# A gated cross-attention and mixture-of-experts kernel: the weights' squares become TensorE products, rows are scaled on GpSimd, and the lists ahead of the experts are laid out anew

## The chip, the cores and the metric

The kernel runs on one core of a Trainium2 chip. A core has five engines that work at the same time and wait for each other by semaphores: TensorE (matrix products, PE in the profile, its weight loads PEld), VectorE (DVE), ScalarE (ACT), GpSimd (POOL) and SyncE (SP, which only issues transfers here). The metric is the device time of one execution in microseconds; less is better.

## What is computed

Four batches of 512 rows with 512 columns go through a gated cross-attention and then through a gated mixture of eight experts:

```
x = x + tanh(g_xattn[0]) * xattn(layernorm(x), ctx_2048)
x = x + tanh(g_ffn[0])   * moe(layernorm(x), Wg, w1, w2)

xattn(x, w): xq = each row's blocks of 128 scaled to amax 448, rounded to float8, scaled back
             wq = each 128x128 block of w scaled to amax 448, rounded to float8, scaled back
             einsum('emk,enk->emn', xq, wq)
moe(x):      probs = softmax(x @ Wg); the two best experts of each row, 640 rows at most per expert
             relu(rows @ w1[e]) @ w2[e], weighted by probs, added back to the rows
```

There are 2048 rows; w1[e] is 512 x 2048 and w2[e] 2048 x 512, all float32.

## The kernel before

Everything ahead of the experts runs once, batch by batch (`b` from 0 to 3, four tiles of 128 rows each, `m`). For each batch the rows' mean and variance are taken (`row_stats`, `row_root`), the rows are centred (`centre`, on ScalarE), their blocks of 128 columns get a scale (`row_scales`), are multiplied by it (`up`), rounded by adding and subtracting a large number that depends on the magnitude (`row_mag` on ScalarE, `round_rows` on VectorE, two halves of a batch), and multiplied back (`down`). The context takes the same way: `context_top`, `context_most`, `context_scales`, `context_up`, `context_mag`, `round_context`, `context_down`. TensorE turns the rows (`turn_x`), multiplies them with the context (`attend`), VectorE adds the product to the rows and takes their statistics (`residual`), and the second norm and the router follow (`norm_var`, `root`, `norm_scale`, `normalise`, `turn_norm`, `copy_norm`, `router`, `keep_logits`). Normalised rows are split into a high half (`halve`) and a low half (`low_rows`) of 16 bits and stored. At the end each row's experts are chosen (`choose`), places are counted (`place`, `first_places`), and the first expert's rows are found by one-hot products (`first_onehots`, `find_rows`); VectorE writes the list of their indices (`first_rows`), GpSimd gathers the rows by it (`gather_x`), TensorE turns them (`turn_slots`) and ScalarE copies them (`first_columns`). Then the loop over experts begins.

Beside that, the first expert's weights need a scale. ScalarE squares both weights (`square`, eight instructions), TensorE sums over the partitions (`sums`), ScalarE takes a root (`norm_root`), VectorE makes a power of two of it (`first_norm`, `first_scale`). With the scale, ScalarE writes the high half of the first weight (`split_w1`) and VectorE the low half (`low_w1`). The low halves stand behind the row list in VectorE's list.

The order on each engine is written out by hand as one list per engine, with a wait inside each step; an engine runs its list strictly in order. GpSimd holds the constants, `context_up` of batches 1 to 3, `context_down` of all four and `low_rows` of batches 0 to 2, then the gathers. The `up` and `down` of the rows are ScalarE's, one instruction for each 128x128 block (line 898); VectorE has `context_up(0)` and `low_rows(3)`. `need(eng, sem, value)` is a wait that falls away at zero, `prep.step` an instruction followed by a wait for its end.

A part of the first split's memory, `w1_split`, serves as room for other tiles until the split is written: `xqT`, `x_mag`, `c_mag` and the unread output of the squares lie in it.

The expert loop holds the products of w1 (line 843 in its first use here, `expert`) and w2 (line 773), and loads the next expert's weights (`load_w1`, `load_w2` on SyncE), the first of them behind the turning of the fifth slot.

## Time and profile before

| | us |
|---|---|
| median of 3 runs (lowest to highest) | 887.35 (886.32 to 888.68) |
| the profiled execution | 887.14 |
| its span, first to last instruction | 885.5 |
| TensorE busy in the span | 810.2 (91%) |
| VectorE busy | 607.0 (69%) |
| ScalarE busy | 365.8 (41%) |
| GpSimd busy | 236.2 (27%) |

All rows shown come from the profiled execution; times in them count from the start of its span. The busy shares are means over the whole span, and the part ahead of the experts, about a fifth of it, has other limits than the rest, so that stretch has to be read by itself. The granted clock of TensorE is given as a share of its higher level.

### The profile page before, as it was taken

What the parts mean: (1) busy time and instruction counts of PE and PEld (TensorE: products, weight loads), DVE (VectorE), ACT (ScalarE), POOL (GpSimd) and SP (SyncE); (2) the same over time, 40 slices, a digit from 0 to 9 for tenths busy, and PEclk for the clock granted to TensorE, in tenths of its full rate; (3) what the DMA queues carried; (4) which work ended last, traced back from release to release, by engine and by line L of the source; (5) the groups of instructions that cost most, each with busy time, mean ns of one, the idle gap of its engine ahead of it and who ended that gap; (6) DMA issues with size and microseconds to landing.
All of it is one profiled execution on the core that took longest, in us unless ns stands there. A gap on an engine that the chain in (4) does not pass through costs nothing.

```text
span 885.5 us, 12028 instructions
## 1 busy us (share of the span) xinstructions
PE 810.2 (91%) x4249; PEld 387.6 (44%) x4250; DVE 607.0 (69%) x988; ACT 365.8 (41%) x587; POOL 236.2 (27%) x208
## 2 busy tenths in 40 slices
PE   0288989679999999999999999999999999999996
PEld 0134558434444444444444444444444444444442
DVE  6999868857485777678678567856785677565430
ACT  4798996434133441444043404340434143314310
POOL 2232332765343023303320322023202320232010
PEclk9999996599999999999999999999999999999998
DMA  8600724474295329425742564256435743412000
GB/s 306 266 0 1 276 105 183 140 238 96 60 230 194 124 86 285 138 95 153 247 154 95 130 226 154 95 123 232 144 105 105 249 133 119 111 44 72 1 25 24
DMA packets 79305, 123.16 MB, mean 139 GB/s; under 512 B 43406, under 2 KB 43422, under 8 KB 75184
## 3 DMA queue, kind: packets, MB, share of 16 engines
q1 hardware_dynamic: 68080, 93.33, 32.9%
q0 software_dynamic: 10912, 29.50, 11.5%
q8 instruction: 15, 0.25, 0.1%
q14 instruction: 10, 0.08, 0.0%
q10 hardware_dynamic: 288, 0.00, 0.0%
HBM read 96.52 MB, written 18.95 MB: 130 GB/s over the span
## 4 chain that ended last, share of the span: by engine, by line
PE 79%; DVE 11%; ACT 4%; issue 3%; DMA 2%; POOL 1%; SPq 0%; POOLq 0%; DVEq 0%; ACTq 0%
PE mm L843 37%; PE mm L773 36%; PE mm L813 2%; ACT region L898 1%; PE mm L752 1%; DVE region L1212 1%; DVE region L1223 1%; DMA w_stage<-in_ctx 1%; DVE region L1254 1%; DVE region L1250 1%; PE mm L553 1%; PE mm L581 1%; DVE region L1272 1%; DVE bn L1276 1%; DMA region<-x_split,row_next 1%
## 5 line engine op out<-in xcount | busy, mean ns | idle before, releaser
L843 PE MATMUL mm<-region,w_split 128*128 128x512 f16 x1536 | 334.7, 380 | 6.6 <-issue 3.4
L773 PE MATMUL mm<-region 128*128 128x512 f16 x1536 | 335.8, 379 | 0.0
L843 PEld LDWEIGHTS mm<-region,w_split 128*128 128x128 f16 x1536 | 150.3, 98 | 189.6 <-issue 8.1
L773 PEld LDWEIGHTS mm<-region 128*128 128x128 f16 x1536 | 148.9, 98 | 181.7 <-issue 4.0
L1128 ACT ACTIVATE region<-mm 128x512 f16<-128x512 f32 x128 | 76.5, 598 | 317.1 <-PE mm L843 311.1
L1553 DVE SCALAR_TENSOR_TENSOR region<-mm,region 128x512 f16<-128x512 f32 x128 | 88.5, 692 | 107.6 <-ACT region L1128 100.9
L479 POOL DMA_INDIRECT out<-region,back_now x40 | 64.0, 1599 | 172.6 <-DVE region L1566 143.1
L1556 DVE SCALAR_TENSOR_TENSOR region<-w_stage,w_scale,region 128x512 f16<-128x512 f32 x128 | 96.2, 752 | 0.0
L1131 ACT ACTIVATE region<-w_stage,w_scale 128x512 f16<-128x512 f32 x128 | 91.4, 714 | 0.0
L1341 DVE TENSOR_REDUCE top<-w_stage 128x1 f32<-128x512 f32 x112 | 76.0, 679 | 3.1 <-DMA w_stage<-in_L_ffn_w 3.1
L1350 DVE SCALAR_TENSOR_TENSOR w_split<-w_stage,w_scale,w_split 128x2048 f16<-128x2048 f32 x32 | 73.7, 2349 | 1.7 <-DVE region L1582 1.7
L1566 DVE SCALAR_TENSOR_TENSOR region<-mm,gate_now,region 128x512 f32<-128x512 f32 x32 | 24.0, 749 | 67.7 <-PE mm L773 67.6
L466 POOL DMA_INDIRECT region<-x_split,row_next x40 | 41.9, 1048 | 103.5 <-issue 89.9
L1345 DVE TENSOR_REDUCE top<-w_stage 128x1 f32<-128x2048 f32 x28 | 62.6, 2276 | 0.0
L456 POOL PARTITION_ALL_REDUCE peak_all<-peak x14 | 5.1, 362 | 213.3 <-DVE peak L1321 213.2
L883 ACT ACTIVATE w_split<-w_stage,w_scale 128x2048 f16<-128x2048 f32 x32 | 61.6, 1994 | 0.0
L1139 ACT ACTIVATE region<-mm 128x512 f16<-128x512 f32 x32 | 19.2, 599 | 99.7 <-PE mm L752 59.8
L1571 DVE SCALAR_TENSOR_TENSOR region<-mm,region 128x512 f16<-128x512 f32 x32 | 22.1, 691 | 48.0 <-ACT region L1139 42.0
L472 POOL DMA_INDIRECT region<-out,row_next x40 | 42.9, 1072 | 30.0 <-DMA out<-region,back_now 18.9
L898 ACT ACTIVATE region<-region 128x128 f32<-128x128 f32 x128 | 39.0, 395 | 4.4 <-DVE region L1217 4.3
L497 POOL DMA_INDIRECT lists<-notes,goals x32 | 32.6, 1019 | 17.3 <-PE mm L843 9.3
L529 PE MATMUL xT_ps<-region 128*16 128x128 f32 x4 | 1.4, 351 | 25.4 <-POOL marks L409 15.0
(195 smaller groups left out, 595.8 us busy)
## 6 DMA issues: line engine op xcount, KB each, us to landing
w_stage<-in_L_ffn_w SPq DMA_DIRECT2D x64, 1024.0 KB, 5.2
x_split<-region SPq DMA_DIRECT2D x8, 512.0 KB, 3.5
out<-region SPq DMA_DIRECT2D x4, 1024.0 KB, 7.5
region<-in_x SPq DMA_DIRECT2D x3, 1024.0 KB, 13.9
w_stage<-in_ctx SPq DMA_DIRECT2D x2, 1024.0 KB, 10.4
region<-in_ctx SPq DMA_DIRECT2D x2, 1024.0 KB, 14.3
region<-in_x SPq DMA_DIRECT2D x4, 256.0 KB, 5.4
region<-x_split,row_next POOLq DMA_INDIRECT x40
```

The costliest lines, as they stand in the source:

```text
L479: pool.indirect_dma_start(out_rows, bass.IndirectOffsetOnAxis(ap=back_now[:, s:s + 1], axis=0), acc[:, s, :], None, bounds_check=S - 1, oo ...
L773: mm = pe.matmul(mm2[s % 2][:, :], hidden[:, hh, f, s * P:(s + 1) * P], w2_split[:, wh, f, :], start=(f == 0 and hh + wh == 0), stop=(f == ...
L843: mm = pe.matmul(products(f), w1_split[:, wh, k, f * P:(f + 1) * P], xT[:, xh * KD + k, 0:WIDE], start=(k == 0 and wh + xh == 0), stop=(k ...
L883: nc.scalar.activation(w1_split[:, 0, k, :], w1_stage[:, k, :], ACT.Copy, scale=w_scale[:, 0:1]).then_inc(q["w1_hi"], 1)
L898: last = nc.scalar.activation(xq[b % 2][:, j * P:(j + 1) * P], xq[b % 2][:, j * P:(j + 1) * P], ACT.Copy, scale=scales[:, b, j:j + 1])
L1128: nc.scalar.activation(hidden[:, 0, f, 0:WIDE], products(f), ACT.Relu).then_inc(q["hidden_hi"], 1)
L1131: nc.scalar.activation(w2_split[:, 0, f, :], w2_stage[:, f, :], ACT.Copy, scale=w_scale[:, 1:2]).then_inc(q["w2_hi"], 1)
L1341: return V.tensor_reduce(top1[:, i:i + 1], part, X, ALU.max, apply_absolute_value=True)
L1345: return V.tensor_reduce(top2[:, k:k + 1], w2_stage[:, WF * k:WF * (k + 1), :].rearrange("p f d -> p (f d)"), X, ALU.max, apply_absolute_v ...
L1350: V.scalar_tensor_tensor(w1_split[:, 1, k, :], w1_stage[:, k, :], w_scale[:, 0:1], w1_split[:, 0, k, :], ALU.mult, ALU.subtract).then_inc( ...
L1553: V.scalar_tensor_tensor(hidden[:, 1, f, 0:WIDE], products(f), 0.0, hidden[:, 0, f, 0:WIDE], ALU.max, ALU.subtract).then_inc(q["hidden_don ...
L1556: V.scalar_tensor_tensor(w2_split[:, 1, f, :], w2_stage[:, f, :], w_scale[:, 1:2], w2_split[:, 0, f, :], ALU.mult, ALU.subtract).then_inc( ...
```

## The change

The computation stays, but for the first weights' scale, which is taken from a sum of products of their upper 16 bits and by halving the exponent of that sum instead of by a root.

- The squares: `gram` multiplies each 128 columns of a weight by themselves, in 16-bit form, into one 128x128 sum; VectorE sums its diagonal (`first_norm`), TensorE spreads the sum over the partitions (`sums`), and `first_scale` halves the exponent by a shift. `square` and `norm_root` go.
- Rows on GpSimd: `rows_up` of batches 1 to 3 in halves and `rows_down` of all batches in tiles. In exchange ScalarE has `context_up(3)`, `context_down(1)` and `context_down(3)`; GpSimd has `context_up` of 0 to 2, `context_down` of 0 and 2, and `low_rows` of all four batches in halves. VectorE has none of these.
- Smaller formulas: the variance's epsilon goes into the root on ScalarE, the inverse root takes four steps for five, the scales of rows and context some steps less.
- Rooms: `xqT`, `x_mag` and `c_mag` move up within `w1_split`, so that `split_w1(0,0)` and `(0,1)` need no wait, while `split_w1(0,2..3)` and `low_w1` get one.
- Transfers: the first batch's rows come as one transfer instead of four; GpSimd's two transfers (gate weights, zeros) follow the constants.
- The lists of all engines ahead of the experts are new. `low_w1` is spread among the earlier steps, `powers` and `places` follow `first_rows`, and `find_gates` follows the turning of the slots on TensorE.

```diff
-        xqT = [room(0, 8), xqT_odd]
-        x_mag = room(8, 4, BF16)
-        unread = room(28, 4, BF16)
-        c_mag = [room(12, 4, BF16), room(16, 4, BF16)]
+        xqT = [room(8, 8), xqT_odd]
+        x_mag = room(20, 4, BF16)
+        c_mag = [room(24, 4, BF16), room(28, 4, BF16)]
...
+            def rows_up(b, h):
                 pool.wait_ge(q["x_up_ready"], b + 1)
+                half = xq[b % 2][:, 2 * h * D:(2 * h + 2) * D].rearrange("p (j n) -> p j n", n=P)
+                scales = x_up[:, b, 2 * h * KD:(2 * h + 2) * KD].unsqueeze(2).broadcast_to([P, 2 * KD, P])
+                nc.gpsimd.tensor_tensor(half, half, scales, ALU.mult).then_inc(x_upped[b], 1)
+
+            def rows_down(b, ms):
+                for m in ms:
+                    pool.wait_ge(q["x_rounded"], 2 * b + m // 2 + 1)
+                    tile = xq[b % 2][:, m * D:(m + 1) * D].rearrange("p (j n) -> p j n", n=P)
+                    scales = x_deq[:, b, m * KD:(m + 1) * KD].unsqueeze(2).broadcast_to([P, KD, P])
+                    nc.gpsimd.tensor_tensor(tile, tile, scales, ALU.mult).then_inc(xq_ready[b], 1)
...
+            def gram(j, k):
+                pe.wait_ge((w1_in, w2_in)[j][k], 16)
+                need(pe, q["sums_read"], j)
+                data = (w1_stage[:, k, :], w2_stage[:, WF * k:WF * (k + 1), :].rearrange("p f d -> p (f d)"))[j]
+                tops = data.bitcast(BF16).rearrange("p (c t) -> p c t", t=2)[:, :, 1]
+                for c in range(NF):
+                    piece = tops[:, c * P:(c + 1) * P]
+                    mm = pe.matmul(gram_ps, piece, piece, start=(k == 0 and c == 0), stop=(k == KD - 1 and c == NF - 1),
+                                   skip_group_check=True)
+                mm.then_inc(q["grammed"], 1)
...
+            def inverse_root(var, twice_root, work, result):
+                prep.step(V.reciprocal(work, twice_root))
+                prep.step(V.scalar_tensor_tensor(work, var, EPS, work, ALU.add, ALU.mult))
+                prep.step(V.scalar_tensor_tensor(work, twice_root, 0.25, work, ALU.mult, ALU.add))
+                prep.step(V.reciprocal(result, work))
...
-                prep.step(V.tensor_scalar(x_safe, x_top, ACT_EPS, None, ALU.max))
-                V.tensor_scalar(x_deq[:, b, :], x_safe, -1.0 / FP8_MAX, None, ALU.mult)
-                prep.step(V.reciprocal(x_top, x_safe))
+                prep.step(V.scalar_tensor_tensor(x_deq[:, b, :], x_top, ACT_EPS, unit448[:, :], ALU.max, ALU.mult))
+                prep.step(V.reciprocal(x_top, x_deq[:, b, :]))
```

The new lists of VectorE and GpSimd, in order, in short form:

```
VectorE: row_stats(0) context_top(0) row_root(0) context_most(0) row_scales(0) context_scales(0) row_stats(1)
 context_top(1) round_rows(0,0) round_context(0) context_most(1) round_rows(0,1) row_root(1) context_scales(1)
 row_scales(1) context_top(2) residual(0,[0]) round_context(1) residual(0,[1]) round_rows(1,0) context_most(2)
 residual(0,[2,3]) round_rows(1,1) norm_var(0) residual(1,[0]) norm_scale(0) row_stats(2) context_scales(2)
 residual(1,[1]) row_root(2) first_norm(0) row_scales(2) context_top(3) first_scale(0) context_most(3)
 round_rows(2,0) context_scales(3) round_context(2) residual(1,[2,3]) norm_var(1) row_stats(3) norm_scale(1)
 round_rows(2,1) row_root(3) row_scales(3) residual(2,[0,1]) round_context(3) round_rows(3,0) round_rows(3,1)
 residual(2,[2,3]) norm_var(2) low_w1(0,0) residual(3,[0]) first_norm(1) norm_scale(2) choose(0) residual(3,[1])
 low_w1(0,1) residual(3,[2]) norm_var(3) residual(3,[3]) norm_var(4) norm_scale(3) norm_scale(4) low_w1(0,2)
 low_w1(0,3) first_scale(1) first_places(0) choose(1) first_onehots(0,8) first_places(1) choose(2)
 first_onehots(8,11) first_places(2) first_onehots(11,16) first_rows powers places gates notes_of_rows list_loads
 first_gates
GpSimd: constants context_up(0) rows_down(0,[0,1]) context_down(0) rows_down(0,[2]) context_up(1) rows_down(0,[3])
 rows_up(1,0) rows_up(1,1) rows_down(1,all) context_up(2) rows_up(2,0) rows_up(2,1) rows_down(2,[0,1])
 context_down(2) low_rows(0,0) low_rows(0,1) rows_down(2,[2,3]) rows_up(3,0) rows_up(3,1) rows_down(3,all)
 low_rows(1..3, both halves) gather_x(0)
```

## Rows read from the trace of the kernel before

**Rows 1.** Windows: stretch, length; busy of PE, PEld, DVE, ACT, POOL; clock; DMA

```profile
11.28:157.35 146.07, 105.56 (x512) 66.11 (x512) 126.30 (x265) 121.39 (x245) 40.49 (x20) 0.93 0.41 156
103.30:139.15 35.85, 33.53 (x165) 21.58 (x164) 23.16 (x53) 33.75 (x59) 13.27 (x4) 1.00 0.32 118
195.32:842.00 646.68, 643.14 (x3376) 291.79 (x3377) 442.62 (x651) 224.02 (x315) 160.18 (x146) 1.00 0.46 137
```

**Rows 2.** The chain of waits, 0 to 230 us: start, length, what

```profile
89.39 2.50 ACT region L898 x9
...
170.74 9.26 PE mm L843 x36
```

**Rows 3.** Waits of VectorE, 100 to 158 us: total, times, longest

```profile
DVE std_b L1180 <- ACT std_b L960: 5.3, 3, 4.8
DVE region L1272 <- PE mm L553: 5.1, 3, 2.4
```

**Rows 4.** Groups by line, ScalarE, 0 to 206 us: count, busy us, mean ns

```profile
L898 ACT ACTIVATE region<-region 128x128 f32<-128x128 f32 x128 | 39.0, 395 | 4.4 <-DVE region L1217 4.3
...
L947 ACT ACTIVATE w_split<-w_stage 128x2048 bf16<-128x2048 f32 x8 | 15.3, 1917 | 0.1
```

**Rows 5.** Timeline of TensorE, 159 to 171 us: start, length, line, count

```profile
159.55 1.90 PE L622 MATMUL marks_ps<-marks,region 128*128 128x2 f16 x55 [2.74 <-DVE marks L1419]
...
167.96 1.03 PE L632 MATMUL mm<-ident,region 128*128 128x128 f16 x8 [0.77 <-DMA region<-x_split,row_next]
```

**Rows 6.** Groups by line and shape, VectorE, 11.2 to 157.4 us

```profile
L1272 DVE SCALAR_TENSOR_TENSOR region<-mm,tanhs,region 128x512 f32<-128x512 f32 x16 | 12.0, 749 | 5.3 <-PE mm L553 5.1
...
L1212 DVE TENSOR_REDUCE region<-region 128x16 f32<-128x2048 f32 x4 | 9.1, 2281 | 0.1
...
L1242 DVE TENSOR_TENSOR w_stage<-w_stage,region 128x2048 f32<-128x2048 f32 x1 | 2.3, 2272 | 0.0
L1284 DVE TENSOR_SCALAR var_eps<-mv 128x4 f32<-128x4 f32 x3 | 2.1, 699 | 0.1
```

**Rows 7.** Groups by line, GpSimd, 0 to 140 us (three more scalings alike)

```profile
L414 POOL TENSOR_TENSOR region<-region 128x2048 f32<-128x2048 f32 x4 | 14.4, 3612 | 36.6 <-DVE region L1238 19.3 <-DVE region L1254 17.4
L438 POOL TENSOR_TENSOR region<-region 128x2048 f16<-128x2048 f32 x3 | 12.7, 4233 | 18.0 <-ACT region L982 18.0
```

**Rows 8.** Timeline of GpSimd and VectorE, two stretches

```profile
112.70 3.61 POOL L414 TENSOR_TENSOR region<-region 128x2048 f32<-128x2048 f32 x1 [7.91 <-DVE region L1254]
...
114.58 1.76 DVE L1284 TENSOR_SCALAR var_eps<-mv 128x4 f32<-128x4 f32 x1
...
134.28 4.08 POOL L438 TENSOR_TENSOR region<-region 128x2048 f16<-128x2048 f32 x1 [9.18 <-ACT region L982]
...
137.34 0.15 DVE L1284 TENSOR_SCALAR var_eps<-mv 128x1 f32<-128x1 f32 x1
...
137.96 0.42 DVE L1181 TENSOR_TENSOR std_b<-var_eps,std_b 128x1 f32<-128x1 f32 x1
```

**Rows 9.** Timeline of VectorE and GpSimd from 162.3 us

```profile
162.35 9.13 DVE L1350 SCALAR_TENSOR_TENSOR w_split<-w_stage,w_scale,w_split 128x2048 f16<-128x2048 f32 x4
...
162.51 3.01 POOL L466 DMA_INDIRECT region<-x_split,row_next  x1 [0.30 <-issue]
```

**Rows 10.** Timeline of VectorE and GpSimd at 100 us

```profile
99.62 1.23 DVE L1254 SCALAR_TENSOR_TENSOR region<-w_split,region 128x1024 f32<-128x1024 bf16 x1
...
100.26 4.53 POOL L438 TENSOR_TENSOR region<-region 128x2048 f16<-128x2048 f32 x1 [4.15 <-ACT region L982]
```

**Rows 11.** Timeline of VectorE and GpSimd, 176 to 179 us

```profile
176.09 0.75 DVE L1556 SCALAR_TENSOR_TENSOR region<-w_stage,w_scale,region 128x512 f16<-128x512 f32 x1
...
176.37 1.37 POOL L497 DMA_INDIRECT lists<-notes,goals  x1 [0.30 <-issue]
178.05 1.00 POOL L497 DMA_INDIRECT lists<-notes,goals  x1 [0.31 <-issue]
```

**Rows 12.** Timeline of VectorE, 179 us

```profile
179.91 0.69 DVE L1341 TENSOR_REDUCE top<-w_stage 128x1 f32<-128x512 f32 x1 [3.06 <-DMA w_stage<-in_L_ffn_w]
```

More of the change, by code:

```diff
@@ L442, in _, with low_rows @@
+            def low_rows(b, h):
+                half = slice(2 * h, 2 * h + 2)
+                pool.wait_ge(q["xn_hi"], 2 * b + h + 1)
+                nc.gpsimd.tensor_tensor(xn_split[:, half, 1, :], xn[:, half, :], xn_split[:, half, 0, :],
+                                        ALU.subtract).then_inc(split_ready[b], 1)
+            context_up(0)
+            rows_down(0, [0, 1])
+            context_down(0)
+            rows_down(0, [2])
             context_up(1)
-            context_down(0)
+            rows_down(0, [3])
@@ L444, in _ @@
+            rows_up(1, 0)
+            rows_up(1, 1)
+            rows_down(1, range(MT))
             context_up(2)
-            context_down(1)
+            rows_up(2, 0)
+            rows_up(2, 1)
+            rows_down(2, [0, 1])
             context_down(2)
-            context_up(3)
-            low_rows(0)
-            context_down(3)
-            low_rows(1)
-            low_rows(2)
+            low_rows(0, 0)
+            low_rows(0, 1)
+            rows_down(2, [2, 3])
+            rows_up(3, 0)
@@ L453, in weight_peak @@
+            rows_up(3, 1)
+            rows_down(3, range(MT))
+            low_rows(1, 0)
+            low_rows(1, 1)
+            low_rows(2, 0)
+            low_rows(2, 1)
+            low_rows(3, 0)
+            low_rows(3, 1)
             def weight_peak(j, n):
@@ new lines, in _ @@
+            context_mag(2)
+            halve(0, 0)
+            copy_norm(0, [0, 1])
+            row_mag(2, 0)
+            normalise(0, [3])
+            copy_norm(0, [2])
+            halve(0, 1)
+            split_w1(0, 0)
+            copy_norm(0, [3])
+            split_w1(0, 1)
+            context_up(3)
+            copy_turned(2, [0])
+            root(1)
+            copy_turned(2, [1])
+            row_mag(2, 1)
+            context_mag(3)
+            first_root(3)
+            centre(3)
@@ L1282, in norm_var @@
                     last = V.bn_aggr(mv2[:, i, :], bn2[:, i // MT % 2, i % MT, :])
[L1283 to L1284 removed]
+                last.then_inc(q["var2"], 1)
             def norm_scale(g):
@@ L1458, in _ @@
             row_stats(0)
+            context_top(0)
             row_root(0)
-            context_top(0)
+            context_most(0)
             row_scales(0)
+            context_scales(0)
             row_stats(1)
-            context_most(0)
+            context_top(1)
             round_rows(0, 0)
-            context_scales(0)
-            context_top(1)
+            round_context(0)
+            context_most(1)
             round_rows(0, 1)
-            context_most(1)
-            context_up(0)
@@ L1470, in _ @@
             row_root(1)
             context_scales(1)
+            row_scales(1)
             context_top(2)
-            row_scales(1)
+            residual(0, [0])
+            round_context(1)
+            residual(0, [1])
+            round_rows(1, 0)
             context_most(2)
-            round_context(0)
+            residual(0, [2, 3])
+            round_rows(1, 1)
+            norm_var(0)
+            residual(1, [0])
+            norm_scale(0)
             row_stats(2)
-            round_rows(1, 0)
+            context_scales(2)
@@ L1492, in _ @@
+            norm_var(1)
             row_stats(3)
-            residual(1, [1])
-            norm_scale(0)
-            first_norm(0)
-            context_most(3)
+            norm_scale(1)
+            round_rows(2, 1)
             row_root(3)
             row_scales(3)
-            round_rows(2, 1)
-            context_scales(3)
-            residual(1, [2])
-            residual(1, [3])
-            norm_var(1)
-            first_scale(0)
-            norm_scale(1)
-            round_rows(3, 0)
@@ L1507, in _ @@
-            residual(2, [0])
-            residual(2, [1])
-            residual(2, [2])
-            round_context(3)
-            residual(2, [3])
+            residual(2, [0, 1])
+            round_context(3)
+            round_rows(3, 0)
+            round_rows(3, 1)
+            residual(2, [2, 3])
             norm_var(2)
-            round_rows(3, 1)
+            low_w1(0, 0)
             residual(3, [0])
+            first_norm(1)
             norm_scale(2)
-            first_norm(1)
-            first_scale(1)
+            choose(0)
@@ L1544, in _ @@
[L1544 to L1546 removed]
+            list_loads()
             first_gates()
```

461 lines of the change are left out of this document (181 added, 280 removed).

## The prediction

> **What bounds the kernel now.** I read the stage windows first, then the chain of waits ahead of the experts, then VectorE's waits, the groups by line, and last the timelines of single stretches.
>
> The windows separate two programs [rows 1]. From 195.32 us TensorE is busy 643.14 of 646.68 us: the experts are a TensorE job whose code the diff leaves alone. So the change is worth what it does to the moment of the first expert product, 170.74 us [rows 2], and to the first 25 us behind that.
>
> Ahead of it two engines matter. From 103.30 to 139.15 us ScalarE is busy 33.75 of 35.85 us [rows 1], and the chain runs through its block scalings, as at 89.39 us [rows 2]. VectorE, from the first top of the context (11.28 us) to the row list of the first expert (157.35 us), is busy 126.30 of 146.07 us [rows 1]; of the rest 5.3 us are waits for ScalarE's root and 5.1 us waits for a product that ScalarE's copies had held up [rows 3]; what remains are the short gaps of its own steps. So the reader is to see ScalarE as the bound of one stretch and VectorE, just behind, as the bound of all the others.
>
> **What leaves ScalarE.** The 8 squares (15.3 us) go to TensorE, and of 128 block scalings of 0.395 us busy (39.0 us) 64 stay: 16 of the first batch's rows and 48 of three context steps that come over from GpSimd [rows 4]. It sheds some 35 us; I therefore count both waits of [rows 3] as gone. TensorE takes eight times 16 products of 128x128. The nearest row above is the turning of a slot, 8 products of that size in 1.03 us [rows 5], the nearest below the expert's products of four times the columns, 36 in 9.26 us [rows 2], a quarter of 0.257 us each; so a quarter of a weight costs 1.0 to 2.1 us, all eight 8 to 17 us. TensorE was idle 40.5 us of the window [rows 1], and only the weight's scale waits for them: I charge nothing. Without that cover, 8 to 17 us would stand on the path.
>
> **VectorE's account.** 146.07 less 5.3 and 5.1 leaves 135.7 us occupied. Out go: the context scaling, 2.3 us; the three wide forms of the variance's epsilon, 2.1 us, two of which were really stalls (below), with the two narrow ones about 2.4; the last batch's low rows, two instructions of 1024 elements at the 1.23 us of a rounding of that size, 2.4 us; one of five steps in eight roots at about 0.2 us and a stall of 0.26, 1.9 us; the means and epsilons of the rows, some 1.7; shorter scale formulas, 1.0; powers and places, moved behind the row list, 1.5. Together 13.2 us [rows 6 to 8]. In come the four low parts of the first weight, 9.13 us [rows 9], which stood behind the row list, and about 1.1 us for the diagonal's reading and two more steps per scale. That gives 132.7 us. The start stays at 11.3 us: the rows now land as one transfer and the context's top no longer has the root ahead of it, but the root comes right behind. So with no new wait the row list comes at 11.3 + 132.7 = 144.0 us, 13.35 us earlier.
>
> **What the account leaves out: GpSimd.** Before, GpSimd had ten wide instructions, seven context scalings of 3.61 us and three low halves of 4.23: 38 us [rows 7]. After, it has five context scalings (18.1), three batches of rows up in halves (1.9 each, 11.4), four of rows down in tiles (1.05 each, 16.8) and four low halves in two pieces (2.14 each, 17.1); these are estimates, scaled by elements with a fixed 0.2 us kept. That is 63 us, 55 of them before the last residual.
>
> Rows show that these are not free for VectorE. At 114.58 a tensor_scalar of 4 columns takes 1.76 us and ends where GpSimd's scaling, begun at 112.70, ends; the one-column form at 137.34 takes 0.15 under a GpSimd instruction, yet the tensor_tensor at 137.96, two inputs from SBUF, takes 0.42 and ends with it at 138.38 [rows 8]. The other way round, a low half that met a rounding (two SBUF inputs) took 4.53 us against a mean of 4.23 with that one in it [rows 7, 10], a list transfer issued under such an instruction of the experts took 1.37 us against 1.00 [rows 11], and a gather under the low parts of the weight 3.01 us [rows 9]. So an instruction of VectorE with two SBUF inputs and an instruction of GpSimd exclude each other, the later one waiting for the end of the earlier, and a waiting one gets in between two of the other's. Reduces, bn_stats and residuals (one input from PSUM) are exempt.
>
> The Trainium skill, SBUF — State Buffer, section Who interferes with whom, states the same as a lock held for a whole instruction, and adds that the order of issue decides who waits. By it the sum is the one below.
>
> No row shows a wide instruction of VectorE waiting; that it would not wait is the first rival.
>
> The lists of before put every wide GpSimd instruction under VectorE work of the exempt kinds: behind round_context(0) came row_stats(2), behind context_scales(2) context_top(3). I placed each GpSimd instruction of the new lists behind the VectorE step that releases it. Covered are context_up(0) (row_stats, context_top), rows_up(1) to rows_up(3) (context_top, residuals), most of rows_down(1) and rows_down(3), context_down(2) (two residuals). Not covered, in us of VectorE's standing: a tile of rows_down between the two halves of round_context(0), 1.05, and the next one ahead of context_most(1), 0.75; context_down(0) in front of round_rows(0,1), 3.6; row_root(1), 1.0; row_scales(1), whose reduce of 2.28 [rows 6] covers only part of context_up(1), 1.4, and then rows_down(0,[3]), 1.05; context_most(2), 0.9; row_root(2) under context_up(2), whose 3.61 one residual of about 1.6 covers, 1.95; round_context(2), two tiles, 1.75; norm_scale(1) behind the low rows, 1.25; row_root(3), 2.05; round_context(3) 0.75; round_rows(3,1) 1.05; low_w1(0,0) and (0,1) behind low rows, 2.9; choose(1) behind the last ones, 2.55. Sum 24.0 us. Behind each stalled instruction stands all the rest of VectorE's list, and ScalarE's and TensorE's later steps wait for that.
>
> Row list: 144.0 + 24.0 = 168.0, 10.65 us later than 157.35.
>
> **Behind the row list.** The fourth gather was issued in 3.01 us while the low parts ran [rows 9]; they are gone from there: 2.0 earlier. But find_gates now stands between the last turn and the first product: 80 products, 55 of them in 1.90 us [rows 5], so 2.9 us and up to 4.4 with the pauses seen, of which the 1.75 us from the turn's end (168.99) to 170.74 cover a part: 1.1 to 2.6 later. I take 0.5 earlier in sum. The fifth gather, and so the next weight's loads behind it, come some 3 us sooner, and VectorE waited 3.06 us for those at 179.91 [rows 12]: half of that, 1.5 us, bounds 0 and 3.
>
> **Edits at nothing.** Two ScalarE tanhs instead of one, under the wait for the first rows. The two POOL-queue transfers (gate weights, zeros) moved behind the constants: the router and the list writes need them tens of us later. The second weight's first load follows product 8 as before and still lands ahead of gram(1,0)'s turn. The exchanged rooms let split_w1(0,0) and (0,1) run without a wait and put waits on products 12 and on the roundings in front of the last pieces, which lie later in the lists anyway; cover gone, each would cost its 2 us.
>
> **Sum.** +10.65 - 0.5 - 1.5 = +8.65 us. The profiled execution took 887.14 us (span 885.5 and 1.6 around it), 0.2 under the median of three: 887.14 + 8.65 = 895.8, say **896 us**. Written with the stalls B, the change is B - 15.35: it loses once the uncovered GpSimd time passes 15.35 us.
>
> **Rivals.**
> *Wide instructions pass (faster).* If only what was seen standing stands, short tensor_tensors and tensor_scalars, B is context_most(1) 0.75, row_scales(1) 1.4, context_most(2) 0.9 and choose(1) 2.55 = 5.6: 877.4 us. For it: no row with a wide VectorE instruction waiting. Against: such instructions do hold GpSimd off [rows 9 to 11], and the short form waits. It decides while B stays under 15.35.
> *VectorE goes first (no change).* If a waiting GpSimd instruction can't enter between two neighbouring VectorE instructions, the tiles inside roundings (3.15), context_down(0) (3.6), 1.3 at low_w1 and 2.15 at choose go: B = 13.8, 885.6 us. Against: in the last low parts each gather got in at a boundary [rows 9].
> *TensorE becomes the bound (slower).* With grams at 2.1 us its work would be 17 us more than before; it would show only where VectorE's 24 us of stalls don't give it time; at most 5 us on top: 901.
>
> **Chances and range.** Forecast 0.55, wide instructions pass 0.21, VectorE first 0.18, TensorE 0.06. A measurement of this kernel tells about 0.3% (2.7 us) from no change. Faster: 0.21 and a third of the second rival, 0.27. Same: the rest of it and the lower edge of the forecast, 0.17. Slower 0.56. B from 20 to 30 gives the forecast's own range, 892 to 902; both signs hold weight, so the range reaches to the first rival, 877 to 902.
>
> **What would show it.** Right: short and wide VectorE instructions with two SBUF inputs whose ends coincide with GpSimd's, summing to 15 us or more, ScalarE with idle time between 85 and 140 us, the row list after 160 us. Wrong: roundings of 1.2 and 2.3 us under running GpSimd instructions, the row list near 145 us; or VectorE waiting for TensorE between 85 and 140 us, which would make the grams the cause.

## The result, and the profile after

The changed kernel takes 895.92 us (median of six runs, 895.18 to 896.80), the kernel before 886.84 (six runs, 886.00 to 889.96): a ratio of 1.0096, 95% interval 1.0079 to 1.0114. The forecast was 896.0 us, slower. The number came out; the three terms behind it did not, and their errors nearly cancel. The profiled executions (897.1 and 887.14 us, spans 895.4 and 885.5) differ by 9.9 us, and four moments divide these:

| moment, us | before | after | difference grows by | forecast |
|---|---|---|---|---|
| row list | 157.35 | 163.13 | +5.8 | +10.65 |
| first expert product | 170.74 | 185.48 | +9.0 | -0.5 |
| end of the first expert's first stage | 218.91 | 229.82 | -3.8 | -1.5 with the next |
| end of the span | 885.5 | 895.4 | -1.0 | |

The windows of the kernel after, columns as in [rows 1]: the stretch up to the row list, and the 55 us in which ScalarE had been the bound.

```profile
11.28:163.13 151.85, 119.37 (x640) 80.53 (x640) 144.34 (x242) 91.74 (x165) 79.61 (x46) 0.88 0.40 150
85.00:140.00 55.00, 52.64 (x246) 35.38 (x247) 52.51 (x73) 40.89 (x76) 34.45 (x17) 0.87 0.32 121
```

ScalarE is down from 121.39 to 91.74 us, GpSimd up from 40.49 to 79.61. VectorE, idle for 19.8 us before [rows 1], is now idle for 7.5 of 151.85: nearly nothing makes it wait by a semaphore any more, and yet it is 5.8 us later. The reason stands in the lengths of its instructions. From the timelines of GpSimd and VectorE after (start, length, engine, line), four of the places:

```profile
32.36 4.67 POOL L411 TENSOR_TENSOR w_stage<-w_stage,region 128x2048 f32<-128x2048 f32 x1
...
33.59 4.52 DVE L1211 SCALAR_TENSOR_TENSOR region<-w_split,region 128x1024 f32<-128x1024 bf16 x1
...
43.80 1.04 POOL L432 TENSOR_TENSOR region<-region 128x512 f32<-128x512 f32 x1
...
43.91 0.96 DVE L1167 SCALAR_TENSOR_TENSOR region<-region,unit 128x16 f32<-128x16 f32 x1
...
70.42 3.61 POOL L411 TENSOR_TENSOR region<-region 128x2048 f32<-128x2048 f32 x1 [3.89 <-DVE region L1189]
...
72.01 2.03 DVE L1137 SCALAR_TENSOR_TENSOR std<-mv,std 128x4 f32<-128x4 f32 x1
...
151.81 2.12 POOL L437 TENSOR_TENSOR region<-region 128x1024 f16<-128x1024 f32 x1 [0.75 <-ACT region L977]
...
151.83 2.38 DVE L1329 SCALAR_TENSOR_TENSOR region<-region 128x256 f32<-128x256 f32 x1
```

A rounding half that takes 1.22 us elsewhere takes 4.52 and ends 1.1 us (its own length) after GpSimd's scaling does (37.03); steps of 0.16 to 0.43 us take 0.96, 2.03 and 2.38. Counted as the excess over the same shape undisturbed there are 19 such instructions, 21.3 us together.

Behind the row list, TensorE's timeline after is what [rows 5] are for before: `find_gates` (L647), then the first product (L845). The bracket is the idle time ahead and what ended it.

```profile
172.73 0.82 PE L647 MATMUL marks_ps<-marks,region 128*128 128x2 f16 x24
174.13 0.20 PE L647 MATMUL marks_ps<-marks,region 128*128 128x2 f16 x2 [0.58 <-issue]
174.84 0.16 PE L647 MATMUL marks_ps<-marks,region 128*128 128x2 f16 x1 [0.51 <-issue]
175.57 0.24 PE L647 MATMUL marks_ps<-marks,region 128*128 128x2 f16 x3 [0.57 <-issue]
177.70 0.21 PE L647 MATMUL marks_ps<-marks,region 128*128 128x2 f16 x2 [1.89 <-issue]
179.84 0.16 PE L647 MATMUL marks_ps<-marks,region 128*128 128x2 f16 x1 [1.94 <-issue]
181.25 0.16 PE L647 MATMUL marks_ps<-marks,region 128*128 128x2 f16 x1 [1.25 <-issue]
181.98 0.18 PE L647 MATMUL marks_ps<-marks,region 128*128 128x2 f16 x1 [0.56 <-issue]
184.08 1.35 PE L647 MATMUL marks_ps<-marks,region 128*128 128x2 f16 x45 [1.92 <-issue]
```

In the kernel before, the 55 products of [rows 5] are followed by these, the last ahead of the turns:

```profile
161.94 0.25 PE L622 MATMUL marks_ps<-marks,region 128*128 128x2 f16 x4 [0.48 <-issue]
162.69 0.26 PE L622 MATMUL marks_ps<-marks,region 128*128 128x2 f16 x4 [0.51 <-issue]
163.45 0.59 PE L622 MATMUL marks_ps<-marks,region 128*128 128x2 f16 x17 [0.49 <-issue]
```

After, 24 products run in 0.82 us, the last 45 in 1.35; between them 11 products take over nine microseconds, with eight pauses (9.2 us) that no semaphore ends ("issue"). GpSimd's timeline in the same time: the first and the last of fourteen indirect transfers, 0.3 us apart, and the next one behind its wait:

```profile
164.19 1.19 POOL L480 DMA_INDIRECT region<-x_split,row_next  x1 [3.58 <-issue]
...
180.91 0.98 POOL L511 DMA_INDIRECT lists<-notes,goals  x1 [0.31 <-issue]
191.57 0.98 POOL L511 DMA_INDIRECT lists<-notes,goals  x1 [9.68 <-PE mm L845]
```

TensorE's pauses end two microseconds after GpSimd falls silent. ScalarE is late in the same time. The fourth turn ends on TensorE at 172.9 us, but ScalarE copies it only five microseconds later, behind an idle time for which the bracket names no engine:

```profile
177.79 1.02 ACT L990 ACTIVATE region<-mm 128x1024 f16<-128x1024 f16 x1 [3.97 <-remote]
```

The first product needs this copy, so it could not have come before 178.8 us even without TensorE's pauses.

Then the whole first stage of the expert runs through, 44.3 us against 48.2, where the kernel before has pauses of TensorE in it, one of 1.25 us up to 181.25 and these two:

```profile
191.29 2.76 PE L843 MATMUL mm<-region,w_split 128*128 128x512 f16 x12 [2.10 <-issue]
195.59 23.48 PE L843 MATMUL mm<-region,w_split 128*128 128x512 f16 x108 [1.53 <-DVE region L1553]
```

After, it begins on a slow TensorE: the granted clock is 0.50 (1.2 GHz) in every five microseconds from 145 to 190 us, TensorE being busy 1.87 of the 10 us from 175 to 185, and 1.00 from 195; before it was 1.00 from 175 on.

### The profile page after: what moved, and what is told of

Read it like the earlier page. It is cut to its first block, busy times and chain, and to the rows that moved or that the text cites. A ratio compares the mean times of both kernels' runs of the same rounds, so it can differ in the third digit from the quotient of the medians.

```text
span 895.4 us, 12194 instructions
## 1 busy us (share of the span) xinstructions
PE 825.2 (92%) x4377; PEld 402.2 (45%) x4378; DVE 615.8 (69%) x957; ACT 333.2 (37%) x506; POOL 267.4 (30%) x233
## 4 chain that ended last, share of the span: by engine, by line
PE 76%; DVE 15%; issue 4%; DMA 2%; POOL 1%; POOLq 0%; SPq 0%; DVEq 0%
PE mm L845 37%; PE mm L775 35%; DVE region L1207 2%; PE mm L815 2%; DVE region L1211 2%; DVE bn L1233 1%; PE mm L754 1%; DVE region L1229 1%; DMA w_stage<-in_ctx 1%; DVE w_split L1313 1%; DVE region L1163 1%; DVE bn L1146 1%; DVE w_stage L1211 1%; DMA lists<-notes,goals 1%; DVE region L1175 1%
## 5 line engine op out<-in xcount | busy, mean ns | idle before, releaser
L845 PE MATMUL mm<-region,w_split 128*128 128x512 f16 x1536 | 335.7, 381 | 0.0
L845 PEld LDWEIGHTS mm<-region,w_split 128*128 128x128 f16 x1536 | 150.9, 98 | 183.3 <-issue 3.8
L1313 DVE SCALAR_TENSOR_TENSOR w_split<-w_stage,w_scale,w_split 128x2048 f16<-128x2048 f32 x32 | 76.5, 2429 | 1.7 <-DVE region L1541 1.7
L480 POOL DMA_INDIRECT region<-x_split,row_next x40 | 38.7, 968 | 93.4 <-issue 93.4
L486 POOL DMA_INDIRECT region<-out,row_next x40 | 40.9, 1022 | 29.8 <-DMA out<-region,back_now 18.7
L432 POOL TENSOR_TENSOR region<-region 128x512 f32<-128x512 f32 x16 | 24.3, 1537 | 30.6 <-DVE region L1211 30.6
L556 PE MATMUL mm<-region 128*128 128x128 f32 x64 | 11.9, 317 | 16.4 <-POOL region L432 16.3
```

What stands on the lines that cost most here:

```text
L486: pool.indirect_dma_start(acc[:, s, :], None, out_rows, bass.IndirectOffsetOnAxis(ap=row_next[:, s:s + 1], axis=0)).then_inc(acc_got[s], 16)
L845: mm = pe.matmul(products(f), w1_split[:, wh, k, f * P:(f + 1) * P], xT[:, xh * KD + k, 0:WIDE], start=(k == 0 and wh + xh == 0), stop=(k ...
L1313: V.scalar_tensor_tensor(w1_split[:, 1, k, :], w1_stage[:, k, :], w_scale[:, 0:1], w1_split[:, 0, k, :], ALU.mult, ALU.subtract).then_inc( ...
```

## The experiments

Two theories went in. *Exclusion*, from the prediction: VectorE's long instructions are waits for GpSimd, and these, not TensorE or ScalarE, make the row list late. For the part behind the row list the prediction had none; *transfers* is the first that I formed: TensorE pauses because of what moves at that time. Their rivals stand with the runs. All ratios are against the kernel before on the same chip. "Row list", "first product" and "first stage ends" are moments of the profiled execution in us, `find_gates` is a length. VectorE's first top of the context, which starts the way to the row list, comes anywhere from 10.71 us (gates_first) to 11.98 (after) in kernels that are alike up to there, so differences of about a microsecond between two moments of the table need not come from an edit.

| run | row list | `find_gates`, us | first product | first stage ends | median us | ratio, 95% interval |
|---|---|---|---|---|---|---|
| before | 157.35 | 4.5 | 170.74 | 218.91 | 886.84 | |
| after | 163.13 | 12.7 | 185.48 | 229.82 | 895.92 | 1.0096 (1.0079 to 1.0114) |
| gates_first | 162.03 | 16.1 | 188.50 | 229.95 | 900.33 | 1.0147 (1.0123 to 1.0171) |
| weights_late | 162.90 | 12.6 | 185.02 | 228.25 | 894.63 | 1.0079 (1.0051 to 1.0106) |
| acc_late | 163.11 | 2.3 | 175.01 | 230.35 | 898.18 | 1.0130 (1.0108 to 1.0153) |
| lists_first | 162.12 | 5.5 | 177.42 | 224.85 | 892.85 | 1.0071 (1.0045 to 1.0097) |
| low_back | 161.24 | 2.3 | 173.28 | 221.81 | 888.54 | 1.0020 (1.0004 to 1.0035) |
| low_split | 161.07 | 5.9 | 176.47 | 220.36 | 888.16 | 1.0019 (1.0002 to 1.0036) |
| tiny_scalings | 153.75 | 12.5 | 175.88 | 218.93 | not compared | |
| rows_scalar | 180.00 | 12.6 | 202.24 | 246.18 | 914.70 | 1.0312 (1.0286 to 1.0339) |
| gram_alone | 157.89 | 4.4 | 170.99 | 222.44 | 887.53 | 0.9994 (0.9981 to 1.0007) |
| before_acc_late | 157.31 | 4.4 | 170.65 | 226.20 | 893.16 | 1.0076 (1.0050 to 1.0101) |
| peak_ahead | 157.56 | 4.5 | 170.80 | 220.55 | 883.55 | 0.9946 (0.9923 to 0.9970) |
| paced_lists | 157.60 | 4.5 | 170.80 | 215.70 | 887.09 | 0.9987 (0.9975 to 0.9999) |

### Behind the row list: what holds find_gates up

**gates_first.** The move of `find_gates` undone.

```diff
+            find_gates()
             turn_slots(0, xT_banks[0])
...
             turn_slots(3, xT_banks[1])
-            find_gates()
```

> The changed kernel with find_gates put back ahead of the four turns. In the changed kernel the 80 short products of find_gates begin at 172.73 us and end at 185.43, with nine pauses that the profile puts down to no engine (9.2 us together); the first expert product follows at 185.48. Theory 'transfers': these pauses come because the products run while the gathers' last pieces, the transposing transfer and the next expert's weights fill the DMA engines; ahead of the turns, at about 166.6, they take 2.5 to 4.5 us as before, the first product comes at 175 to 177, and of the 9 us some 3 to 5 are lost again in pauses of the first expert: 888 to 892 us. Rival 'the products themselves': 80 short products at the 0.50 clock, or this piece of code, cost 12 us wherever they stand: first product at 184 or later, 895 us or more.

Neither theory fits. (The expectation counts nine pauses in the kernel after; its rows show eight.) TensorE's timeline in this run:

```profile
165.60 1.47 PE L647 MATMUL marks_ps<-marks,region 128*128 128x2 f16 x49 [3.60 <-DVE marks L1386]
...
170.09 0.28 PE L647 MATMUL marks_ps<-marks,region 128*128 128x2 f16 x5 [1.20 <-issue]
...
181.49 0.17 PE L647 MATMUL marks_ps<-marks,region 128*128 128x2 f16 x1 [1.23 <-issue]
```

49 products run at once, so the products themselves are cheap; then pauses of up to 1.25 us go on until shortly after the last list write that GpSimd issues ahead of its wait (it ends at 180.8), and the turns queue behind them. Where `find_gates` stands isn't the cause; the first stage ends at the same 229.9. The profiled execution took 896.84, the timed ones 900.2 to 901.3; where those lose the rest is in no trace and stays open.

**weights_late.** One wait on SyncE.

```diff
+            sp.wait_ge(q["gates_found"], 1)
             with nc.sync.Fori(0, E - 1) as e:
                 load_w1(e + 1, e * KD)
```

> The changed kernel in which SyncE begins the second expert's weights only when find_gates is done; nothing else moves. Theory 'transfers', narrow form (it is the weights that hold TensorE up): find_gates ends some 6 to 9 us sooner than 185.43, the first product comes at 177 to 180, VectorE then waits up to 5 us for the later weights: 888 to 893 us. Rival (the gathers, the list writes or the transposing transfer hold it up, or nothing of the DMA): find_gates ends at 184 to 186 as in the changed kernel, the weights come up to 8 us later and the time is 896 to 902 us.

The pauses stay (8.8 us): the next expert's weights don't hold TensorE up. They aren't missed either, which the rival had wrong. What is common to the three kernels is that the pauses end 2 us after GpSimd's issuing does. That made the second form of *transfers*: GpSimd's indirect transfers do it.

**acc_late.** GpSimd is silent until the first product is done.

```diff
+            pool.wait_ge(q["mm1_done"], 1)
             gather_acc()
```

> The changed kernel in which GpSimd, after the five gathers of the first expert's rows, waits for the first expert product before it issues the five gathers of the accumulator and the list writes. In the changed kernel and in the three variants of it already run, TensorE's pauses in find_gates end about 2 us after GpSimd's last indirect transfer ahead of its own wait (181.9 and 184.1 us in the changed kernel, 180.8 and 182.9 with find_gates first, 181.7 and 183.8 with late weights), wherever find_gates begins. Theory 'GpSimd's transfers starve TensorE': with the issues gone the pauses after 174 go, find_gates ends at 175 to 177, the first product follows, 8 to 10 us sooner, and the time is 885 to 889 us. Rival 'this stretch of code comes slowly whatever the others do': find_gates ends at 183 to 186 and the time stays at 894 to 897 us.

TensorE, ScalarE and GpSimd in this run:

```profile
172.68 2.32 PE L648 MATMUL marks_ps<-marks,region 128*128 128x2 f16 x80
175.01 14.55 PE L846 MATMUL mm<-region,w_split 128*128 128x512 f16 x60
```

```profile
188.54 0.60 ACT L1085 ACTIVATE region<-mm 128x512 f16<-128x512 f32 x1 [2.92 <-remote]
...
194.95 0.60 ACT L1085 ACTIVATE region<-mm 128x512 f16<-128x512 f32 x1 [5.20 <-remote]
...
204.08 0.60 ACT L1085 ACTIVATE region<-mm 128x512 f16<-128x512 f32 x1 [7.93 <-remote]
```

```profile
169.47 0.94 POOL L480 DMA_INDIRECT region<-x_split,row_next  x1 [0.30 <-issue]
180.02 0.94 POOL L486 DMA_INDIRECT region<-out,row_next  x1 [9.61 <-PE mm L846]
```

All 80 products in 2.32 us without one pause, and the first product 10.5 us sooner: that settles that the pauses come from GpSimd's transfers. But the time didn't fall: the ratio is 1.0130 against 1.0096. GpSimd now issues without a break from 180.0 to 201.7, beside the first pass through the expert's code, and ScalarE stands idle for 2.9, 5.2 and 7.9 us ahead of three copies; the products of the last two had been done at 189.6 and 192.7. TensorE waits for it in turn, and the stage takes 55.3 us. The pauses moved to the engine that was then at work.

**lists_first.** Four small list writes at once, the large gathers late.

```diff
-            gather_acc()
             for i in range(NT):
                 for w in range(2):
                     need(pool, q["mm1_done"], min(NF, note_after(2 * i + w)))
+                    if 2 * i + w == FREE_NOTES:
+                        gather_acc()
```

> As before it, but GpSimd writes its four free list entries at once, behind the first five gathers, and holds only the accumulator's gathers back. A list write takes GpSimd 1.0 us as a gather does, and moves about 1 KB instead of 256 KB. If GpSimd's issuing itself holds TensorE's code up, the pauses go on until the fourth write, about 176 us, find_gates ends at 178 to 180 and the time lies 2 to 4 us above the run with both held back. If the gathers' traffic does it, find_gates ends as early as with both held back, within 1 us, and the times are equal within 0.3%.

It is the issuing, not the size of what moves: with writes of 1 KB the pauses go on until 175.9 (2.6 us in all), and end 1.3 us after the fourth write's end at 174.6. `find_gates` ends at 177.3, or 178.3 counted from acc_late's row list. The time missed its mark: 5.3 us under acc_late, as the burst of transfers behind is shorter and the stage takes 47.4 us.

**low_back.** The low parts of the first weight stand behind VectorE's notes again.

```diff
-            low_w1(0, 0)
...
             list_loads()
+            low_w1(0, 0)
+            low_w1(0, 1)
+            low_w1(0, 2)
+            low_w1(0, 3)
             first_gates()
```

> The changed kernel with one of its moves undone: the four low parts of the first weight stand again behind VectorE's notes, ahead of the reading of the gates. Two things are expected. First, VectorE's list ahead of the row list is 11.9 us shorter (3.80, 3.46 and twice 2.35 us), so the row list comes between 151 us and, if the last logits are then what it waits for, 157. Second, the theory of the runs with held transfers: TensorE's code arrives late while GpSimd issues indirect transfers without a break, and in the kernel before the low parts broke that row (gathers of 3.0 and 1.96 us instead of 0.95). With them back, the gathers become longer again, the pauses in find_gates fall from 9 us to 1 to 4, the first product comes at 167 to 173, and the time is 880 to 888 us. Rival (the pauses have to do with find_gates behind the turns alone): 8 us or more of pauses, the first product only as much earlier as the row list, 888 to 892 us.

VectorE, GpSimd and TensorE in this run:

```profile
167.70 9.13 DVE L1313 SCALAR_TENSOR_TENSOR w_split<-w_stage,w_scale,w_split 128x2048 f16<-128x2048 f32 x4
```

```profile
167.60 0.95 POOL L480 DMA_INDIRECT region<-x_split,row_next  x1 [0.30 <-issue]
168.85 2.02 POOL L486 DMA_INDIRECT region<-out,row_next  x1 [0.30 <-issue]
```

```profile
170.94 2.32 PE L647 MATMUL marks_ps<-marks,region 128*128 128x2 f16 x80
173.28 17.62 PE L845 MATMUL mm<-region,w_split 128*128 128x512 f16 x72
194.22 2.31 PE L845 MATMUL mm<-region,w_split 128*128 128x512 f16 x5 [3.33 <-issue]
```

The low parts, two SBUF inputs each, hold GpSimd's transfers to 2.0 us instead of 0.95, and `find_gates` runs without a pause, although it stands behind the turns. The pause of 3.33 us comes later, when GpSimd has issued at full pace from 179.2 to 191.8. 7.4 of the 9.1 us are back. The row list missed its mark: 11.9 us less work brought 1.9 us. VectorE now waits, up to the row list:

```profile
DVE region L1229 <- PE mm L567: 4.8, 2, 2.7
DVE unit L1266 <- PE marks_ps L612: 3.5, 1, 3.5
```

Both are TensorE's. The low parts had stood in waits for TensorE that would have come anyway.

### Ahead of the row list: is it exclusion

**tiny_scalings.** GpSimd's block scalings shrunk to a column of each block.

```diff
-                parts = ctx[b].rearrange("p (j n) -> p j n", n=P)
+                parts = ctx[b].rearrange("p (j n) -> p j n", n=P)[:, :, 0:1]
...
-                nc.gpsimd.tensor_tensor(tile, tile, scales, ALU.mult).then_inc(xq_ready[b], 1)
+                nc.gpsimd.tensor_tensor(tile[:, :, 0:1], tile[:, :, 0:1], scales[:, :, 0:1],
+                                        ALU.mult).then_inc(xq_ready[b], 1)
```

> Work left out: the changed kernel in which GpSimd's block scalings (context and rows, up and down) touch one column of each block of 128, so that the numbers are not the reference's; instructions, waits and lists are as in the changed kernel, the low halves of the rows stay whole. Theory 'exclusion': the stalls under the scalings, 13 of the 20 to 21 us measured, go, the 6 to 7 us under the low halves stay, and the row list comes at 149 to 152 us instead of 163.1. Rival 'TensorE is next': with the squares on it TensorE was busy 40.0 of 40.0 us from 100 to 140 in the run of the squares alone; then VectorE waits for TensorE's products instead, 5 us or more, and the row list comes at 155 to 159.

Of the 21.3 us of stalls 3.8 are left, all beside low halves, where 6 to 7 were expected; the first three VectorE instructions shown with the result take 1.23, 0.18 and 0.17 us (the fourth, under a low half, still 2.38). So GpSimd's scalings are the cause of these stalls, as exclusion says. The row list comes 9.4 us sooner, 1.1 of them by an earlier start (10.90 us against 11.98), so 8.3 for 17.5 us of stalls: VectorE waits instead 4.0 us for TensorE's products and 4.0 for ScalarE's steps, and TensorE is busy 54.59 of the 55 us from 85 to 140. Both theories have a part; exclusion loses half its price to what is next. From here on the run isn't compared, since its router chooses from other numbers.

**rows_scalar.** `rows_down` back to ScalarE.

```diff
-            rows_down(0, [0, 1])
...
+            down(0, [0, 1])
             copy_turned(0, [0, 1])
...
```

> The changed kernel with the 16 scalings of rows_down given back to ScalarE in blocks of 128 columns (64 of 0.395 us, 25 us); GpSimd keeps the rest, VectorE's and TensorE's lists are unchanged. Theory 'exclusion' (a GpSimd instruction and one of VectorE with two SBUF inputs don't run together): the stalls of VectorE that stand under a rows_down tile, about 7 to 8 of the 21.1 us measured in the changed kernel, go, the others stay; GpSimd's next pieces also begin sooner. Row list at 155 to 158 instead of 163.1, time 888 to 891 us. Rival 'ScalarE is still the bound of 85 to 140 us': VectorE waits for ScalarE or TensorE by more than 5 us in all, the row list is not ahead of 163, 895 us or more.

The stalls fell from 21.3 to 11.2 us, by more than the 7 to 8 expected; but VectorE waits 15.9 us for products, 7.8 for a magnitude from ScalarE and 2.5 for a turn, and the row list is 17 us later. ScalarE was busy 41.86 of 55 us from 85 to 140, so it is rather where I put the steps in its list than their sum; the run doesn't separate the two. The rows on GpSimd have a price, but giving them back in this way costs more.

**gram_alone.** The squares alone, in the kernel before.

```diff
+            gram(0, 0)
...
-            square(0, 0)
...
```

> The kernel before with one part of the change alone: the squares of the first weights as TensorE products (and the scale's formulas that go with them); all else, GpSimd's lists among it, as before. Theory (ScalarE bounded the stretch from 85 to 140 us): ScalarE sheds 15.3 us, VectorE's two waits of 5.3 and 5.1 us shrink or go, the row list comes 5 to 10 us ahead of 157.35, and the time is 877 to 882 us. Rival (VectorE's own list bounds it, or the 128 added products at up to 0.26 us each delay the turns): row list within 2 us of 157.35, time 885 to 889 us.

It came as the rival said. Windows of the kernel before and of this run, columns as in [rows 1]:

```profile
100.00:140.00 40.00, 37.68 (x184) 24.46 (x183) 26.93 (x58) 37.90 (x64) 16.31 (x4) 0.99 0.39 143
100.00:140.00 40.00, 40.00 (x243) 26.95 (x241) 26.10 (x56) 30.51 (x54) 17.49 (x4) 1.00 0.39 145
```

ScalarE goes from 37.90 to 30.51 of 40 us, and TensorE from 37.68 to 40.00: the added products (16 in 0.92 us) find no idle time, and VectorE's waits of 5.3 and 5.1 us [rows 3] stay at 5.1 and 6.6. ScalarE wasn't the one bound of that stretch: TensorE, with 2.3 us idle before, stood just behind it. Since the run gives TensorE what it takes from ScalarE, it doesn't show what ScalarE's relief alone would be worth.

### Versions

**low_split**: low_back with two of the four low parts ahead of `choose(1)`, and `find_gates` ahead of the turns.

> The changed kernel with two low parts in front of the last choices, two behind the notes, and find_gates ahead of the turns. If VectorE waits for the last logits in the run with all four low parts behind, two of them fit into that wait: row list no later than there, or up to 4.6 us later if it doesn't wait; behind the row list only 4.6 us of low parts stand, so the first product can come 2 to 4 us sooner than there, unless TensorE's pauses grow because GpSimd's transfers are held up less: then find_gates and the turns take 5 us or more longer and the gain is gone. 878 to 885 us by the first, 886 to 895 by the second.

The row list stands 0.2 us ahead of low_back's; counted from the first top of the context (10.87 us here, 11.95 there) it is 0.9 us later, so most of the 4.6 us fits into the wait. `find_gates` has 2.9 us of pauses and the turns come later. Equal to low_back.

**before_acc_late**: acc_late's wait in the kernel before.

> The kernel before with GpSimd's wait alone: accumulator gathers and list writes held until the first expert product. If GpSimd's transfers starve TensorE there too, the pauses without a releaser at 180.0 and 189.2 us (1.25 and 2.10) and part of the 1.5 us at 162 shift or go, 0 to 4 us: 883 to 887 us. Rival: the pauses only move behind the wait, because the transfers do: within 0.3% of the kernel before.

Slower: the stage grows from 48.2 to 55.6 us, again by pauses in front of ScalarE (8.0 us the longest). My reading, which no further run tests: in the kernel before, the accumulator's gathers run while the low parts slow them; taken out of there, they cost more.

**peak_ahead** and **paced_lists**, from the kernel before:

```diff
+            weight_peak(0, 1)
             pool.wait_ge(q["lists_out"], 16 * 2 * NT)
...
-                weight_peak(0, e + 1)
...
+                if not last:
+                    weight_peak(0, e + 2)
```

> A version meant to beat both kernels: the kernel before, with GpSimd's maximum over the partitions for the second expert's first weights issued behind the last list write instead of behind the landing of all of them (4.97 us of GpSimd's wait) and the load of the entries. In both kernels VectorE waits 9.6 to 9.9 us for that maximum in the first expert and TensorE then 1.6 us for VectorE. If those 1.6 us are all that reaches the end, 884.5 to 886 us; if VectorE's wait has held up more behind it, down to 882. Rival: nothing waits for VectorE there but the 1.6 us, and the entries' load, now behind the maximum, costs as much in the later experts: within 0.3% of the kernel before.

> The same, and GpSimd writes no list entry before the third product of the first expert and then three per two products, with the maximum after the 23rd write, so that between the accumulator's gathers and the lists it is silent for about 2 us and never issues without a break until the expert's first stage is over. In the kernel before that stage takes 48.2 us (170.74 to 218.9), with pauses of TensorE and waits for ScalarE without a releaser of 6.7 us in it; in the changed kernel, whose list writes wait 9.7 us and then come three per two products, it takes 44.3, at half clock for the first. If TensorE's and ScalarE's code comes in time then, the stage takes 42 to 45 us and the time is 880 to 884 us. Rival: the writes that are left behind the stage (some 9) hold up the second stage's code and VectorE's reading of the list, and what is won is lost: 885 to 890.

peak_ahead beats both kernels: it takes 0.9946 of the time before. GpSimd in the kernel before and in peak_ahead:

```profile
225.03 0.98 POOL L497 DMA_INDIRECT lists<-notes,goals  x1 [0.30 <-issue]
230.98 0.96 POOL L502 DMA_DIRECT2D entries<-lists  x1 [4.97 <-DMA lists<-notes,goals]
231.97 0.32 POOL L456 PARTITION_ALL_REDUCE peak_all<-peak  x1
```

```profile
226.67 0.98 POOL L497 DMA_INDIRECT lists<-notes,goals  x1 [0.30 <-issue]
227.69 0.31 POOL L456 PARTITION_ALL_REDUCE peak_all<-peak  x1
232.52 0.97 POOL L504 DMA_DIRECT2D entries<-lists  x1 [4.52 <-DMA lists<-notes,goals]
```

VectorE's wait for the maximum falls from 9.6 to 3.6 us and TensorE's 1.6 us for VectorE go. The second expert's first product comes 47.6 us behind the end of the first stage instead of 52.0. paced_lists has the shorter first stage of the two (44.9 us, as expected) and loses what it won there in the way its rival said. TensorE in the second stage, while GpSimd writes the nine entries left (220.7 to 232.1):

```profile
227.11 0.40 PE L760 MATMUL mm<-w_split,region 128*32 128x512 f16 x2 [0.34 <-issue]
229.22 0.42 PE L760 MATMUL mm<-w_split,region 128*32 128x512 f16 x3 [1.71 <-issue]
230.65 0.38 PE L760 MATMUL mm<-w_split,region 128*32 128x512 f16 x1 [1.01 <-issue]
```

48 such products take 11.6 us here and 2.8 in peak_ahead.

## Why the prediction came out, and where it was wrong

- **What bounds it.** Right that the change is worth what it does to the first expert product and shortly behind: from the end of the first stage on, the spans differ by 1.0 us. Wrong that ScalarE alone bounds 85 to 140 us with VectorE behind it: gram_alone takes 7.4 us of ScalarE's load out of 100 to 140 and TensorE holds the row list at the same place. The 5.1 us that VectorE waits for a product [rows 3] I put down to ScalarE's copies; TensorE, busy 37.68 of those 40 us, waits for such a copy (L940) only 1.6 us there.
- **VectorE's account.** 132.7 us and a row list at 144.0 without waits. Measured: 163.13 less 21.3, 141.8. The start was 0.7 us late; VectorE's idle time fell by 12.3 us [rows 1], where I had counted 10.4. But 144.0 would not have been reached: with the scalings' stalls gone the row list comes at 153.75, with 11.9 us of low parts gone at 161.24, because waits for TensorE, and in the first of these runs for ScalarE too, take the place. "Change = B - 15.35" fails for a small B: at tiny_scalings' 3.8 us it puts the row list at 147.8.
- **Exclusion.** Right in kind and place: the fifteen places named all show stalls, 21.3 us for 24.0: context_down(0) in front of round_rows(0,1) 3.3 for 3.6, choose(1) 2.6 for 2.55, row_root(2) 1.9 for 1.95. The first rival (wide instructions pass) is refuted by the 4.52 us. So is the second (VectorE goes first) as a rule: the boundary between two roundings lets GpSimd in at 28.5 and 87.5 us. The lock that the Trainium skill, SBUF — State Buffer, Who interferes with whom, states agrees with the trace: 19 stalls of 21.3 us, 3.8 us left in tiny_scalings.
- **Row list.** 168.0 forecast, 163.13 measured: 4.9 too late, 2.7 by the stalls and 2.2 by the account.
- **Behind the row list: the step that failed.** "1.1 to 2.6 later" for `find_gates` behind the turns. From the last turn's end (172.9 us) to the first product it is 12.5 us instead of 1.75, 10.8 later. The gathers' gain was 1.8 us for 2.0. I had seen the three pauses of 0.5 us before and put them into the bound as they were, without asking what they came from. (The 2.9 us for the products were a little high too: 55 in 1.90 us makes 2.8 for 80, and undisturbed they take 2.32.) The runs: the pauses come from GpSimd issuing indirect transfers without a break, and the low parts that I moved ahead of the row list had slowed those transfers [rows 9]. I booked the longer gather as a loss that goes, 2.0 us, and didn't see the pauses it was preventing.
- **The next weights**, -1.5: 4.8 us came back, for another reason. Later weights cost nothing (weights_late); 3.8 us are the first stage, which lost its pauses (4.9 us before) while GpSimd was silent from 181.9 to 191.6 us and then issued with breaks. The last 1.0 us lies behind the second expert's first product and within the spread of the runs.
- **Edits at nothing.** The squares on TensorE take 12.7 us in all, within the 8 to 17 forecast. VectorE waits for none of TensorE's products from 85 to 140 us, so they cost nothing here; with the scalings' stalls gone it waits 4.0 us for such products on its way to the row list (tiny_scalings), and in the kernel before the squares on TensorE win nothing (gram_alone).
- **The sum.** +8.65 forecast, +9.9 in the profile: -4.9, +9.5 and -3.3 of error. The right total is luck in good part: each of the three errors is larger than the 1.25 us that is left.

## What to carry to other kernels

Instructions of VectorE with two SBUF inputs and of GpSimd can be laid out like jobs on one machine: walking both lists gave 24.0 us of stalls where 21.3 came. A burst of indirect transfers from GpSimd should be kept away from stretches where TensorE or ScalarE run many short or new instructions, by a wait that ends behind them or by breaks; a pause in the rows that no semaphore ends is a price to be explained before code is moved. And a step that seems to lose time (a gather held to 3 us) may be what keeps another going.

## What the runs showed of the hardware

TensorE and ScalarE pause while GpSimd issues indirect transfers without a break. TensorE's pauses in `find_gates` are 9.2 us in 11 products, none with GpSimd silent (acc_late) or held to 2.0 us a transfer (low_back), and they come with writes of 1 KB (2.6 us beside four of them, lists_first) as with gathers of 256 KB. That the engines' code then comes late is a reading, not shown: of the queues that the profile calls "instruction", one transfer falls between 172 and 186 us, against eight pauses:

```profile
q8 instruction: 1, 0.02, 0.4%
```

The Trainium skill, Runtime: NRT & Kernel Launch, Instruction fetch mechanics, has each engine fetch its instructions ahead through a DMA queue of its own, in blocks of 16 KiB, at a cost that is mostly hidden. If these pauses are such fetches, the cost isn't hidden here: 9.2 us. How GpSimd's issuing delays them stays open.
